# Graph layer and expert layer on one core: pass 2's accumulators preset by two engines, last results awaited block by block

**Trace summary.** How to read it: one execution, slowest core, us unless ns; L and a number is a source line. 1 busy time by engine, 2 the same in 40 slices (tenths; PEclk the granted TensorE clock), 3 DMA queues, 4 the chain that set the end, 5 groups by cost and what they waited for, 6 DMA issues and landing times.

```text
span 2717.5 us, 42122 instructions
## 1 busy us (share of the span) xinstructions
PE 2097.5 (77%) x6300; PEld 1056.7 (39%) x6301; DVE 2104.1 (77%) x5554; ACT 709.3 (26%) x1926; POOL 1855.8 (68%) x1938
## 2 busy tenths in 40 slices
PE   1767777767776777756999999999999995679991
PEld 1633334433444444422222222222222221569891
DVE  8988887766677777678888888888888888876774
ACT  8611111000000000012333333333333333734430
POOL 1667777777777777767777777777777774167354
PEclk9977776778889888868999999999999998579996
DMA  4233333363444444343333333333333335247674
GB/s 117 99 87 103 103 102 102 105 167 107 133 146 145 148 146 142 105 135 116 105 104 106 105 104 105 105 104 105 105 104 105 105 105 171 82 155 232 204 216 133
DMA packets 189291, 337.38 MB, mean 124 GB/s; under 512 B 40149, under 2 KB 129431, under 8 KB 189207
## 3 DMA queue, kind: packets, MB, share of 16 engines
q0 software_dynamic: 89280, 243.91, 31.2%
q1 hardware_dynamic: 99927, 92.55, 10.7%
HBM read 273.02 MB, written 63.30 MB: 124 GB/s over the span
## 4 chain that ended last, share of the span: by engine, by line
POOL 39%; issue 19%; DMA 19%; PE 9%; DVE 3%; ACT 3%; ACTq 2%; POOLq 1%; DVEq 0%
POOL ring L513 34%; DMA ring<-h_rows,stage 9%; DMA ring<-xw_rows,stage 8%; PE ps L1422 5%; POOL expert_rows L560 4%; POOL rows L571 2%; PE ps L1533 2%; PE ps L1543 2%; ACTq L662 2%; ACT stage L656 1%; ACT ring L675 1%; PE ps L1521 0%; ACTq L656 0%; DVE rows L1320 0%; ACTq L666 0%
## 5 line engine op out<-in xcount | busy, mean ns | idle before, releaser
L1422 PE MATMUL ps<-ring,onehot 128*128 x3712 | 1667.0, 565 | 422.9 <-ACTq L677 232.8
L970 DVE TENSOR_TENSOR rows<-rows,ps 128x257 f32 (+1 forms) x1856 | 1028.1, 554 | 457.5 <-PE ps L1422 414.3
L1422 PEld LDWEIGHTS ps<-ring,onehot 128*128 128x128 f32 x3712 | 670.7, 211 | 1407.4 <-issue 1375.3
L513 POOL DMA_INDIRECT ring<-xw_rows,stage x832 | 798.1, 959 | 264.5 <-issue 228.2
L513 POOL DMA_INDIRECT ring<-h_rows,stage x832 | 798.4, 960 | 258.7 <-issue 227.9
L957 DVE TENSOR_SCALAR onehot<-iota_row,erow,nblk 128x128 f32<-128x128 f32 x1888 | 690.2, 368 | 2.4 <-issue 2.0
L675 ACT ACTIVATE ring<-ring 128x256 f32<-128x256 f32 x832 | 346.4, 416 | 670.8 <-DMA ring<-h_rows,stage 670.8
L656 ACT COPY stage<-idx_i 128x8 int32 (+1 forms) x208 | 40.8, 197 | 927.5 <-DMA ring<-xw_rows,stage 563.8
L560 POOL DMA_INDIRECT expert_rows<-rows,idx_i x98 | 100.0, 1020 | 123.5 <-DVEq L1234 94.2
L838 DVE TENSOR_TENSOR big<-big 128x256 f32<-128x256 f32 x448 | 176.8, 435 | 3.7
L571 POOL DMA_INDIRECT rows<-expert_results,idx_i x91 | 90.0, 989 | 97.6 <-DMA expert_results<-ring 70.5
(11 more groups left out here) (168 smaller groups left out, 1092.9 us busy)
## 6 DMA issues: line engine op xcount, KB each, us to landing
expert_rows<-zeros SPq DMA_DIRECT2D x17, 896.0 KB, 4.5
ring<-expert_rows SPq DMA_DIRECT2D x119, 128.0 KB, 2.6
expert_results<-ring SPq DMA_DIRECT2D x119, 128.0 KB, 2.5
ring<-xw_rows,stage POOLq DMA_INDIRECT x832, 2.8
ring<-h_rows,stage POOLq DMA_INDIRECT x832, 2.7
xw_rows<-rows SPq DMA_DIRECT2D x7, 896.0 KB, 4.1
h_rows<-rows SPq DMA_DIRECT2D x7, 896.0 KB, 4.2
rows<-in_x SPq DMA_DIRECT2D x6, 896.0 KB, 11.1
```

What stands on the lines that cost most here:

```text
L513: pool.indirect_dma_start(ring[:, (slot + 1) % TURN, 0:D], None, table, bass.IndirectOffsetOnAxis(ap=stage[:, h, c:c + 1], axis=0))\
L970: v.tensor_tensor(row, row, bank[(GROUP * h + c) % ACC_BUFS][:, 0:width], ALU.add).then_inc(added, 1)
L1422: mm(bank[s % ACC_BUFS][:, 0:width], onehot[:, h, c, :], ring[:, ds(chunks[c] % TURN, 1), 0:width].rearrange("p a d -> p (a d)"), start=Tr ...
```

**Old kernel.**

| | before |
|---|---|
| time, median of 3 runs | 2722.06 us (2719.92 to 2723.77) |
| profiled execution | 2719.19 us, span 2717.5 us |
| busy share | PE 77%, DVE 77%, POOL 68%, ACT 26% |
| granted TensorE clock, mean | 0.888 |
| gathers of pass 2, x832 | mean 960 ns of GpSimd each |
| squares of pass 2 on ScalarE, x832 | mean 416 ns each |
| chain that ended last | POOL 39%, issue 19%, DMA 19%, PE 9% |

**Task.**

```python
# graph layer, X = layernorm(x), edges (row, col)
deg = segment_sum(ones, row)
denom = maximum(deg, 1)[:, None]
neigh_mean = segment_sum(X[col], row) / denom
H = relu(X @ W_root + neigh_mean @ W_neigh + b)
diffs = abs(H[row] - H[col]) ** 2
x = x + tanh(segment_sum(diffs, row) / denom)
# expert layer, tokens = layernorm(x), the two best experts of each token
for e in range(8):
    y = gelu(tokens @ w1[e] + b1[e]) @ w2[e] + b2[e]
    out = out + combine[:, e:e + 1] * y
x = x + out          # out began as tokens
```

**Change tried.** Between the passes, the 49 presets of the first halves, one-input `tensor_scalar` operations on VectorE, are split: ScalarE does the first 24 as activations with a scale for each row, VectorE the other 25 as `scalar_tensor_tensor` with a tile of zeros as second input. The first 16 one-hot matrices of pass 2 are made in the last turn of pass 1's loop, in place of 16 that were made there and never used. In the last part of the expert layer each of 14 blocks has a semaphore of its own for its two results, in place of one for each group of 7 blocks. The last group's output is stored in runs of 3, 3 and 1 blocks in place of 6 and 1, each as soon as its blocks are combined.

```diff
--- before.py
+++ after.py
@@ -71,10 +71,12 @@
 CLEAR_CHUNKS = 7
 CLEARS = EXP_CHUNKS // CLEAR_CHUNKS
 CLEAR_GAP = 20
+LAST_RUN = 3
 LATE_AT = (0, 1, 2, 4, 5)
 TOTALS_AT = 3
 COMBINE_FROM = (54, 61, 101, 109, 116)
 ACC_BUFS = 4
+ACT_HALVES = 24
 assert LIST_ENTRIES % TURN == 0 and LIST_CHUNKS // GROUP <= P and BLOCKS + 2 < 2 * ENTRY_TURNS
 assert TAB_LEN[1] <= TAB_Q * P and TAB_LEN[0] % TAB_Q == TAB_LEN[1] % TAB_Q == 0 and BLOCKS % 2 == 1
 assert BLOCKS % TBLK == 0
@@ -312,7 +314,8 @@
         ct_ready = sem("ct_ready")
         xc_in = [sem(f"xc_in{i}") for i in range(XC_BUFS)]
         y_stored = [sem(f"y_stored{i}") for i in range(YC_BUFS)]
-        y_in = [sem(f"y_in{g}") for g in range(TGRP)]
+        y_in = [sem(f"y_in{g}") for g in range(PART_FROM[PARTS - 1])]
+        y_last = [sem(f"y_last{j}") for j in range(PART_BLOCKS[PARTS - 1])]
         t1_done, xcT_ready, w1_ready, l1_done = sem("t1_done"), sem("xcT_ready"), sem("w1_ready"), sem("l1_done")
         gelu_done = sem("gelu_done")
         l2_done, y_ready, combined = sem("l2_done"), sem("y_ready"), sem("combined")
@@ -474,10 +477,17 @@
             while stored < EXP_CHUNKS:
                 store_chunk(stored)
                 stored += 1
-            for g in range(out_groups, TGRP):
+            for g in range(out_groups, TGRP - 1):
                 sp.wait_ge(grp_done, g + 1)
                 store(g)
-            sp.wait_ge(out_stored, 32 * TGRP)
+            last = (TGRP - 1) * TBLK
+            for n in range(0, TBLK - 1, LAST_RUN):
+                t = last + n
+                sp.wait_ge(combined, TOP_K * (t + LAST_RUN))
+                sp.dma_start(blocked(out[t * P:(t + LAST_RUN) * P, :]), rows[:, t:t + LAST_RUN, 0:D]).then_inc(out_stored, 16)
+            sp.wait_ge(combined, TOP_K * BLOCKS)
+            sp.dma_start(out[(BLOCKS - 1) * P:N_NODES, :], rows[0:LAST_ROWS, BLOCKS - 1, 0:D]).then_inc(out_stored, 16)
+            sp.wait_ge(out_stored, 32 * (TGRP - 1) + 16 * (1 + (TBLK - 1) // LAST_RUN))
 
         @block.gpsimd
         def _(pool):
@@ -569,7 +579,8 @@
                         for r in range(TOP_K):
                             c = pick_column(t, r)
                             pool.indirect_dma_start(y_room(t, r), None, y_dram[j],
-                                                    bass.IndirectOffsetOnAxis(ap=places[:, c:c + 1], axis=0)).then_inc(y_in[g], 16)
+                                                    bass.IndirectOffsetOnAxis(ap=places[:, c:c + 1], axis=0))\
+                                .then_inc(y_last[t - first] if j == PARTS - 1 else y_in[g], 16)
 
             for j in range(PARTS):
                 send(j)
@@ -720,6 +731,9 @@
             half = stage_pass(CHUNKS, True)
             put(0, 0)
             put(0, 1)
+            for t in range(ACT_HALVES):
+                act.wait_ge(h_stored[t // TBLK], 16)
+                act.activation(rows[:, t, 0:D], rows[:, t, 0:D], ACT.Identity, scale=neg_half[:, t:t + 1]).then_inc(halves_set, 1)
             half(0, 0, None)
             half(0, 1, (0, 0))
             with act.Fori(1, last) as i:
@@ -957,10 +971,11 @@
                 v.tensor_scalar(onehot[:, slot // GROUP, slot % GROUP, :], iota_row[:, :], erow[:, ds(chunk, 1)],
                                 nblk[:, ds(k, 1)], ALU.subtract, ALU.is_equal).then_inc(oh_made, 1)
 
-            def add_half(i, h, base, lo, width, first, sort=None):
+            def add_half(i, h, base, lo, width, first, sort=None, next_pass=False):
                 k0 = TURN * i + GROUP * h
                 blocks = table_values(blk_row, k0, BLOCKS - 1)
-                chunks = table_values(chunk_row, k0 + TURN, CHUNKS)
+                ahead = GROUP * h if next_pass else k0 + TURN
+                chunks = table_values(chunk_row, ahead, CHUNKS)
                 for c in range(GROUP):
                     k = base + k0 + c
                     row = rows[:, ds(blocks[c], 1), lo:lo + width].rearrange("p a d -> p (a d)")
@@ -968,7 +983,7 @@
                         dve.wait_ge(added, k)
                     dve.wait_ge(mult_done, k + 1)
                     v.tensor_tensor(row, row, bank[(GROUP * h + c) % ACC_BUFS][:, 0:width], ALU.add).then_inc(added, 1)
-                    make_one_hot(k0 + c + TURN, chunks[c], GROUP * h + c)
+                    make_one_hot(ahead + c, chunks[c], GROUP * h + c)
                     if sort:
                         sort(k0 + c)
 
@@ -1037,6 +1052,7 @@
 
             dve.wait_ge(tab_loaded, 16 * 4)
             dve.wait_ge(rows_zero, TGRP)
+            dve.wait_ge(zeros_set, 1)
             first_one_hots()
 
             sort = sorted_list(1)
@@ -1072,9 +1088,11 @@
                 root_turn(i)
             root_turn(last_root)
             root_turn(last_root + 1)
-            with dve.Fori(last_root + 2, ENTRIES // TURN) as i:
+            with dve.Fori(last_root + 2, ENTRIES // TURN - 1) as i:
                 for h in range(2):
                     add_half(i, h, 0, D, D + 1, False)
+            for h in range(2):
+                add_half(ENTRIES // TURN - 1, h, 0, D, D + 1, False, next_pass=True)
 
             dve.wait_ge(added, ENTRIES)
             step(v.tensor_copy(deg[:, :], rows[:, :, 2 * D]))
@@ -1090,11 +1108,10 @@
                     own = rows[:, ds(t, 1), 0:D].rearrange("p a d -> p (a d)")
                     v.scalar_tensor_tensor(own, rows[:, ds(t, 1), D:2 * D].rearrange("p a d -> p (a d)"),
                                            rden[:, ds(t, 1)], own, ALU.mult, ALU.add).then_inc(h_sum, 1)
-            first_one_hots()
-            for g in range(TGRP):
-                dve.wait_ge(h_stored[g], 16)
-                for t in range(g * TBLK, (g + 1) * TBLK):
-                    v.tensor_scalar(rows[:, t, 0:D], rows[:, t, 0:D], neg_half[:, t:t + 1], None, ALU.mult).then_inc(halves_set, 1)
+            for t in range(ACT_HALVES, BLOCKS):
+                dve.wait_ge(h_stored[t // TBLK], 16)
+                v.scalar_tensor_tensor(rows[:, t, 0:D], rows[:, t, 0:D], neg_half[:, t:t + 1], zeros[:, :],
+                                       ALU.mult, ALU.add).then_inc(halves_set, 1)
             dve.wait_ge(rows_clear, TGRP)
             dve.wait_ge(halves_set, BLOCKS)
             with dve.Fori(0, ENTRIES // TURN) as i:
@@ -1311,8 +1328,11 @@
 
             def combine(g, j):
                 t = g * TBLK + j
+                if g >= PART_FROM[PARTS - 1]:
+                    dve.wait_ge(y_last[t - TBLK * PART_FROM[PARTS - 1]], 16 * TOP_K)
+                elif j == 0:
+                    dve.wait_ge(y_in[g], 16 * TOP_K * TBLK)
                 if j == 0:
-                    dve.wait_ge(y_in[g], 16 * TOP_K * TBLK)
                     dve.wait_ge(based, min(t + TBLK, BLOCKS))
                 for r in range(TOP_K):
                     if r:
@@ -1474,7 +1494,7 @@
             with pe.Fori(last_root + 2, ENTRIES // TURN) as i:
                 multiply_turn(i, 0, D + 1, arrived)
 
-            made[0] = ENTRIES + TURN
+            made[0] = ENTRIES
             with pe.Fori(0, ENTRIES // TURN) as i:
                 multiply_turn(i, ENTRIES, 2 * D, squared)
```

**Estimate beforehand.** GpSimd's gathers were taken to pace pass 2, so the first gather's delay reaches the end. First gather 10.9, block-by-block combining 5.6 and smaller last store 2 sum to 18.5 us: 2722.1 to 2703.6, range 2699 to 2711.

**Effect.** Run time went down by 0.52%.

The changed kernel takes 2707.46 us (median of 5 runs, 2706.89 to 2708.49) against 2722.06 before (median of 5, 2719.92 to 2723.77): 14.6 us less, ratio 0.9948, 95% interval 0.9937 to 0.9959, all of it below 1. The profiled execution has a span of 2704.6 us, 12.9 less than the one of before.

A forecast was written before the change was run, and what follows sets the result against it.

The forecast's parts named there:

- What bounds pass 2: Rest of pass 2: paced by GpSimd's gathers, 320 in 400.00 us, 1.25 each; the first gather's loss reaches the end.
- What holds the first gather: Start of pass 2: VectorE's one-input operations in a row hold GpSimd; without them the first gather falls from 11.83 to 0.95 us.
- the first term: Start of pass 2: taking the one-input presets away shortens the first gather, 11.83 - 0.95 = 10.9 us gained.
- ScalarE's presets hidden behind the ring of gathered rows: Start of pass 2: squares start 7 to 9 us before 1243.89; TensorE's spare time and 16 ring slots hide ScalarE's remaining delay.
- The end: Kernel's end: awaiting block by block saves 5.6 us, a small last store 1 to 3 us, counted as 2.
- The sum: Whole kernel: 10.9 + 5.6 + 2 = 18.5 us less, from 2722.1 to 2703.6 us.
- The range: Whole kernel: 2704 us predicted, between 2699 and 2711; faster 0.94, same 0.04, slower 0.02.
- The way to no gain: Start of pass 2: presets delay first gathers and squares as before; only the tail gains, about 2715 or 2720; same 0.04.

**Why the prediction was right in its size and wrong in one step.**

The kernel went from 2722.06 to 2707.46 us, 14.6 less; 18.5 less were forecast, 2703.6 us, with a range of 2699 to 2711. The gain has two causes: pass 2's first gather is over and the second issued 8.0 us earlier, counted from pass 1's last, because VectorE's presets end earlier and hold GpSimd for a shorter time, and 7.1 us less work and waiting stand behind the last fetch of expert results. Each was measured alone. With only the start of pass 2 changed the kernel took 2712.68 us (ratio to before 0.9963, interval 0.9949 to 0.9978), and with only the end changed 2714.4 us (ratio 0.9973, interval 0.9963 to 0.9984). By these medians the two save 9.0 and 7.3 us of 2721.73; by the traces, from pass 1's last gather to the end of the span, 7.3 and 7.2 of 1521.5. The medians alone, with their intervals, don't rank the two.

- **What bounds pass 2: right.** GpSimd issues a gather every 1.25 us, in 400 us 320 of them before and after the change, so the delay of its first gather reaches the end. The gathers from the second to the last took 1038.4 us before and 1039.1 after: nearly nothing was given back.
- **What holds the first gather: wrong, and the step that failed.** The forecast took it that only one-input VectorE operations hold GpSimd up, because GpSimd's memsets ran at a plain 1.59 us beside two-input ones, and put the first gather of the changed kernel at 0.95 us. It took 3.87. With all 49 presets as two-input operations on VectorE it took 13.37 us and ended 0.83 us after VectorE's run. With the second input moved to PSUM, VectorE and ScalarE as busy as before, it took 0.95. The inference went from a memset, which reads nothing, to an indirect gather, which reads its row numbers from SBUF. Nor could the memsets tell the two forms apart: in the kernel before, one beside a run of one-input one-hot operations took 1.59 us as well, and there VectorE waited, one of its operations taking 1.805 us where the median is 0.335. The Trainium skill states the difference between a memset and a gather in "SBUF — State Buffer", section "Who interferes with whom": "A DVE instruction with two SBUF inputs contends with a GpSimd instruction that reads SBUF, not with one that only writes it". The traces agree: memset 1.59 us and gather 13.37 us beside the same two-input run. The same section says that VectorE's two-port modes, which a `tensor_scalar` can enter, contend with GpSimd; here a memset beside one-input presets took 4.36 us, and the gather was held as well. Why the memset waited beside the presets, and VectorE beside the one-hot operations, no run shows.
- **The size of the first term follows from that.** Forecast 11.83 - 0.95 = 10.9 us; the stretch from pass 1's last gather to pass 2's second went from 46.4 to 38.4 us, 8.0. The missing 2.9 us are 3.87 - 0.95. What earned the 8.0 is not the form of VectorE's operation but how early its run ends: ScalarE took 24 of the 49 presets, and 5.45 us of one-hot matrices no longer stood ahead of them. With all 49 presets two-input on VectorE the first gather was 13.37 us long, longer than before. With ScalarE's share and the one-input form kept, it was 1.96 us long. No run moved the one-hot matrices alone, so how the 8.0 us divide between them and ScalarE's share stays open.
- **ScalarE's presets hidden behind the ring of gathered rows: right.** ScalarE was busy with presets until 1238.37 and the first square came at 1239.42 against 1243.89, 4.5 us earlier, or 8.0 when the 3.5 us by which pass 1 ended later are taken off; 7 to 9 were forecast. With the zeros in PSUM the second gather started at 1235.91, the first product only at 1240.46, and the stretch from pass 1's last gather to the end still fell by 2.3 us more (1502.8 against 1505.1), close to the 2.5 us between the passes.
- **The end: right, its two parts a little off.** Forecast 5.6 us for combining block by block and 2 us, between 1 and 3, for a smaller last store. From the last fetch's issue to the last store's issue it went from 9.84 us (2710.91 - 2701.07) to 3.79 (2699.11 - 2695.32), 6.05 less. From that store to the span's end it went from 6.6 to 5.5 us, 1.1 less. There the wait for the output's transfers did fall by the forecast 2.0 us, from 5.7 to 3.7, but SyncE's wait for TensorE's sequencer, at the kernel's end too, rose from 0.2 to 1.3 us; the forecast had no such term, and what that sequencer still did is not shown. Together the time from the last fetch's issue to the end fell by 7.1 us, from 16.4 to 9.3, and so it did when the end was changed alone. Awaiting by block and the smaller stores were not run apart.
- **The sum.** 8.0 + 7.1 = 15.1 us by the traces, 14.6 by the medians. The two profiled spans differ by only 12.9 us: pass 1's last gather started at 1196.0 us in the one of before and at 1199.5 in the other, and the remaining stretches, the later gathers of pass 2 and from there to the last fetch, came out 0.8 us longer and 2.0 shorter. With pass 1's code as before that gather also started at 1199.0, and over seven kernels between 1196.0 and 1200.9, so nothing ties the 3.5 us to the change.
- **The range** of 12 us is four times the 2.9 us of the failed step, so the time's falling into it says nothing for that step: the forecast sum lies inside with the first gather at 0.95 us (2703.6) and at the measured 3.87 (2706.5).
- **The way to no gain** that the forecast named, first gathers and squares as late as before, did not come about in the changed kernel. It is what happens when VectorE does all 49 presets with two inputs: its one run took 2714.6 us, 0.2 from the kernel with the changed end alone.

**What to carry to other kernels.**

When GpSimd issues indirect gathers, keep long unbroken runs of VectorE operations away from the moment the gathers start: one-input operations and operations with two SBUF inputs both held the gather until 0.83 us after their run ended. What counts is when the run ends, or whether its second input can lie in PSUM; to judge interference, look at the same kind of GpSimd instruction, as beside two-input operations a memset ran at its plain 1.59 us where a gather was held for 13.37. Look also at the longest of VectorE's operations beside it, as the one that waits can be VectorE. Where results arrive one after the other at the end of a kernel, wait for each by itself and leave only one block's work and a small store behind the last.

**What the runs showed of the hardware.**

A GpSimd gather whose issue takes 0.95 us was held for as long as VectorE's operations followed one another without a gap, not for one instruction only: over some 42 one-input presets in the kernel before (1230.25 to 1241.25 at 0.26 us each) and over 31 two-input ones (1231.56 to 1244.10 at 0.40 us each) with all presets two-input on VectorE. It ended 0.82 or 0.83 us after the last one in all four kernels in which this was read: one-input in two, two-input in two.

A memset took 1.59 us beside two-input runs. Beside one-input presets it took 4.36 us, and ended 1.53 us after a pause of 0.32 us in VectorE's run. Beside the one-input one-hot matrices of the kernel before it took 1.59 us, and one of VectorE's operations took 1.805 us against a median of 0.335.

A run of 25 `scalar_tensor_tensor` with the second input in PSUM took 9.87 us against 9.99 with it in SBUF, and held neither the memset beside it (1.59 us) nor the gather (0.95 us).
